# Attention and feed-forward kernel: a reordered schedule (maxima 28 tiles ahead, side jobs and loads moved), and maxima and side jobs taking four PSUM banks in turn

## The diff under test

- `LAG` goes from 26 to 28, and one more visit of maxima (`m_visit(9)`) stands before the loop.
- The tables that place the side jobs are new; in most batches they come at other visits and partly in another order.
- `ps_side` goes; `ps_m` has four banks, and maximum tiles and side jobs take them in the order in which TensorE makes them. TensorE waits for whoever last had the bank: `m_done`, or one of two counters, `act_evac` and `dve_evac`, that take the place of `side_evac`.
- A group's sums `u_sb` go to DRAM in one DMA of 128 rows in place of four of nine rows.
- On SyncE, `load_heads` stands before `store_max(4b + 1)`, `load_rden` before `store_k`, and `store_u` and `load_ffn` move; on GpSimd and VectorE some jobs change places.

```diff
-LAG = 26
+LAG = 28
 SIDE_OF = [
-    {1: ("q", 1), 5: ("k", 1), 9: ("v", 1), 13: ("w12", 1), 17: ("xnT", 2), 11: ("out0", -1), 15: ("out1", -1)},
-    {1: ("q", 1), 3: ("k", 1), 7: ("v", 1), 15: ("w12", 1), 19: ("xnT", 2), 11: ("out0", -1), 13: ("out1", -1)},
-    {2: ("q", 1), 6: ("k", 1), 10: ("v", 1), 14: ("w12", 1), 18: ("xnT", 2), 11: ("out0", -1), 13: ("out1", -1)},
+    {1: ("q", 1), 3: ("k", 1), 5: ("v", 1), 9: ("w12", 1), 13: ("out0", -1), 15: ("out1", -1), 17: ("xnT", 2)},
+    {1: ("q", 1), 3: ("k", 1), 7: ("v", 1), 11: ("w12", 1), 13: ("out0", -1), 15: ("out1", -1), 19: ("xnT", 2)},
+    {0: ("q", 1), 2: ("k", 1), 6: ("v", 1), 10: ("w12", 1), 14: ("out0", -1), 16: ("out1", -1), 18: ("xnT", 2)},
 ]
+LAST_OF = {9: ("out0", -1), 11: ("out1", -1)}
...
-SIDE_AT |= {0: ("xnT", 1), 3: ("k", 1), 5: ("w12", 0)}
+SIDE_AT |= {0: ("xnT", 1), 5: ("w12", 0), 9: ("v", 1), 13: ("w12", 1)}
...
+IN_TURN = [3] + [m % ROUND for m in range(LAG - ROUND, LAG)]
+TURN = [LAG - ROUND + n for n in range(-1, ROUND)]
+for v in range(VISITS):
+    TURN += [n + LAG for n in range(ROUND * v, ROUND * (v + 1)) if n + LAG < TILES]
+    TURN += [SIDE_AT[v]] if v in SIDE_AT else []
+TURN_OF = {what: n for n, what in enumerate(TURN) if n > 0}
+def bank_of(what):
+    if what not in TURN_OF:
+        return what % ROUND
+    return IN_TURN[TURN_OF[what] % len(IN_TURN)]
+def before_in_bank(what):
+    if what not in TURN_OF or TURN_OF[what] < len(IN_TURN):
+        return what - ROUND
+    before = TURN_OF[what] - len(IN_TURN)
+    return TURN[before] if before > 0 else None
...
-        ps_m = ctx.enter_context(nc.psum_tensor("ps_m", [P, 3, T], F32))
+        ps_m = ctx.enter_context(nc.psum_tensor("ps_m", [P, 4, T], F32))
-        ps_side = ctx.enter_context(nc.psum_tensor("ps_side", [P, T], F32))
...
+            def wait_bank(what):
+                before = before_in_bank(what)
+                if before in JOBS:
+                    pe.wait_ge(dve_evac if before[0] in OUTPUT else act_evac, left(*before))
+                elif before is not None and before >= 0:
+                    pe.wait_ge(m_done, before + 1)
...
-                if m >= ROUND:
-                    pe.wait_ge(m_done, m - ROUND + 1)
-                nc.tensor.matmul(ps_m[:, m % ROUND, :], rows(q_stack, group, i, M_ROWS)[:, c * P:(c + 1) * P],
+                wait_bank(m)
+                nc.tensor.matmul(ps_m[:, bank_of(m), :], rows(q_stack, group, i, M_ROWS)[:, c * P:(c + 1) * P],
...
+            m_visit(9)
             pe.wait_ge(start_act, len(START_EVACS))
...  GpSimd, in each batch
+                if 0 < b < B - 1:
+                    multiply_b1(b + 1)
                 split_max(4 * b + 2)
...
-                split_max(4 * b + 3)
                 if b + 2 < B:
                     inverse_std(b + 2)
                     normalise(b + 2)
+                split_max(4 * b + 3)
...  SyncE
-                for j in range(GH):
-                    sp.dma_start(u_dram[GH * g + j, :, :], u_sb[32 * j:32 * j + HD + 1, g, :]).then_inc(u_out[g], 16)
+                sp.dma_start(u_dram[GH * g:GH * g + GH, :, :].rearrange("j r t -> (j r) t"), u_sb[:, g, :]
+                             ).then_inc(u_out[g], 16)
...
                 if b > 0:
                     tiles_done(4 * b - 1)
                     load_stack(3)
-                    if not last:
-                        sp.wait_ge(side_mm, job("w12", b) + 1)
-                        load_ffn(b + 1)
                     store_u(b - 1, 3)
-                store_max(4 * b + 1)
+                if 0 < b < B - 1:
+                    sp.wait_ge(side_mm, job("w12", b) + 1)
+                    load_ffn(b + 1)
                 if b > 0:
                     load_heads(b - 1)
+                store_max(4 * b + 1)
...
                 if b > 0:
                     store_rden(b - 1)
+                    load_rden(b - 1)
                 if not last:
                     sp.wait_ge(qk_split, 4 * b + 4)
                     store_k(0)
                     store_u(b, 0)
-                if b > 0:
-                    load_rden(b - 1)
                 store_max(4 * b + 2)
```

More of the change, by code:

```diff
@@ L87 @@
 SIDE_OF = [
[3 rows of a table removed]
-]
-SIDE_AT = {first_visit(b) + v: (name, b + of) for b in range(B) for v, (name, of) in SIDE_OF[b % 3].items()
[3 rows of a table added]
+]
+LAST_OF = {9: ("out0", -1), 11: ("out1", -1)}
+SIDE_AT = {first_visit(b) + v: (name, b + of) for b in range(B)
+           for v, (name, of) in (SIDE_OF[b % 3] if b < B - 1 else LAST_OF).items()
            if 0 <= b + of < B}
-SIDE_AT |= {0: ("xnT", 1), 3: ("k", 1), 5: ("w12", 0)}
+SIDE_AT |= {0: ("xnT", 1), 5: ("w12", 0), 9: ("v", 1), 13: ("w12", 1)}
 JOBS = [SIDE_AT[v] for v in sorted(SIDE_AT)]
@@ L99, in job, with left @@
     return JOBS.index((name, b))
+OUTPUT = ("out0", "out1")
+ACT_JOBS = [name for name in JOBS if name[0] not in OUTPUT]
+DVE_JOBS = [name for name in JOBS if name[0] in OUTPUT]
+def left(name, b):
+    return (DVE_JOBS if name in OUTPUT else ACT_JOBS).index((name, b)) + 1
+IN_TURN = [3] + [m % ROUND for m in range(LAG - ROUND, LAG)]
[13 more added lines that the diff above has]
+    return TURN[before] if before > 0 else None
 START = ["xnT", "qd0", "kd0", "q", "k", "qd1", "kd1", "v", "gram", "b1T", "wo2"]
@@ L166, in build @@
         k_dram = nc.dram_tensor("k_scratch", [H, HD, NP, NP, T], F32).ap()
-        u_dram = nc.dram_tensor("u_scratch", [H, HD + 1, T], F32).ap()
+        u_dram = nc.dram_tensor("u_scratch", [H, 32, T], F32).ap()
         edge_dram = nc.dram_tensor("edge_scratch", [NP, NPAIR, T], F32).ap()
         r_dram = nc.dram_tensor("r_scratch", [H, T], F32).ap()
-        ps_m = ctx.enter_context(nc.psum_tensor("ps_m", [P, 3, T], F32))
+        ps_m = ctx.enter_context(nc.psum_tensor("ps_m", [P, 4, T], F32))
         ps_e = ctx.enter_context(nc.psum_tensor("ps_e", [P, 3, T], F32))
         ps_u = ctx.enter_context(nc.psum_tensor("ps_u", [P, T], F32))
-        ps_side = ctx.enter_context(nc.psum_tensor("ps_side", [P, T], F32))
         x0_in, x_in, ident_in, direct_in, lomask_in, qk_in, wv_in, const_in, edge_in, edge0_in, ffn_in, bias_in = map(
@@ L184, in build @@
         direct_hi, direct_done = sem("direct_hi"), sem("direct_done")
-        side_mm, side_evac = sem("side_mm"), sem("side_evac")
+        side_mm, act_evac, dve_evac = sem("side_mm"), sem("act_evac"), sem("dve_evac")
         start_split, qk_split, q_stored, k_stored = map(sem, ["start_split", "qk_split", "q_stored", "k_stored"])
@@ L211, in max_tile @@
             return m // GROUP, 2 * (t // 8) + (t % 2 ^ 1), t % 8 // 2
[L213 to L217, removed]
+        start_bank = {"xnT": ps_m[:, 3, :], "qd0": ps_e[:, 0, :], "kd0": ps_e[:, 1, :], "q": ps_m[:, 3, :],
+                      "k": ps_e[:, 2, :], "qd1": ps_e[:, 0, :], "kd1": ps_e[:, 1, :], "v": ps_m[:, 3, :],
+                      "gram": ps_e[:, 2, :], "b1T": ps_m[:, 3, :], "wo2": ps_e[:, 2, :]}
+        last_cells = [ps_e[:, 0, 0:D], ps_e[:, 1, 0:D], ps_e[:, 2, 0:D], ps_m[:, 3, 0:D]]
         def started(name):
@@ L226, in _ @@
         def _(pe):
-            def begin(name):
-                if name > 0:
-                    pe.wait_ge(side_evac, name)
+            def wait_bank(what):
[4 more added lines that the diff above has]
+                    pe.wait_ge(m_done, before + 1)
             def transpose4(bank, src):
@@ L307, in pv @@
                     else:
-                        pe.wait_ge(side_evac, job("v", b) + 1)
+                        pe.wait_ge(act_evac, left("v", b))
                 for j in range(GH):
@@ L316, in untranspose @@
                     pe.wait_ge(m_done, TILES)
+                    pe.wait_ge(act_evac, len(ACT_JOBS))
+                    pe.wait_ge(dve_evac, len(DVE_JOBS))
                 if g >= 2:
@@ L327, in side_job @@
             def side_job(name, b):
-                bank = ps_side[:, :]
-                begin(job(name, b))
+                bank = ps_m[:, bank_of((name, b)), :]
+                wait_bank((name, b))
                 if name == "xnT":
@@ L429, in _ @@
             pv(TILES // GH - 1)
-            begin(len(JOBS))
             for c in range(C):
@@ L462, in evac @@
                 act.wait_ge(side_mm, index + 1)
-                copy(dst, src).then_inc(side_evac, 1)
+                copy(dst, src).then_inc(act_evac, 1)
             def v_cells(b):
@@ L480, in evac_u @@
                 if group >= NG:
-                    act.wait_ge(u_out[group % NG], 64 * (group // NG))
+                    act.wait_ge(u_out[group % NG], 16 * (group // NG))
                 copy(u_sb[:, group % NG, :], ps_u[:, :]).then_inc(u_done, 1)
@@ L489, in evac_side @@
             def evac_side(name, b):
-                index = job(name, b)
+                index, bank = job(name, b), ps_m[:, bank_of((name, b)), :]
                 if name == "xnT":
-                    evac(index, xnT[:, b % 3, :], ps_side[:, :])
+                    evac(index, xnT[:, b % 3, :], bank)
```

(56 more changed lines are left out.)

## What the kernel has to compute

```python
x  = L0_attn_x                                   # (8, 512, 128)
xn = layernorm(x)
q, k = split_heads(xn @ Wq), split_heads(xn @ Wk)
v_r = einsum('bhnd,sd->bhns', split_heads(xn @ Wv), rope)
s  = softmax(q @ k^T / sqrt(8))                  # 8 x 16 score matrices of 512 x 512
a  = einsum('bhnt,ts->bhns', s @ v_r, rope)
attn = merge_heads(a) @ Wo + bo
ffn  = (xn[g] @ W1[g]^T + b1[g]) @ W2[g]^T + b2[g]   # one weight set per batch g
return x + attn + ffn
```

## The kernel as it stood

| | |
|---|---|
| median of 3 runs | 426.35 us (425.75 to 429.41) |
| profiled execution, its own time | 426.76 us |
| profiled execution, span | 424.9 us |
| mean granted TensorE clock | 0.988 |
| TensorE matmul busy | 399.9 us (94%) |
| VectorE busy | 343.9 us (81%) |
| ScalarE busy | 318.9 us (75%) |
| GpSimd busy | 124.3 us (29%) |
| chain that ended last | PE 76%, DMA 9%, ACT 6%, SyncE's queue 3%, POOL 2%, DVE 2% |

### Its profile

The page is one execution under the profiler, slowest core; times in us unless marked ns, Lnnn a source line. Parts: engine busy times, 40 slices in busy tenths (PEclk is TensorE's granted clock), DMA queues, the critical chain, the costliest instruction groups (busy, mean ns, idle before and its releaser), DMA issues.

```text
span 424.9 us, 7280 instructions
## 1 busy us (share of the span) xinstructions
PE 399.9 (94%) x2534; PEld 185.9 (44%) x2534; DVE 343.9 (81%) x623; ACT 318.9 (75%) x627; POOL 124.3 (29%) x189
## 2 busy tenths in 40 slices
PE   8889989999999899999999999998899989999996
PEld 5454435434453344434443355333454434443433
DVE  2998986979898877999788998898579978899612
ACT  7307876888788766988777887887579877788883
POOL 5172325043411425025420435025140351000100
PEclk9999998999999989999999999999899999999999
DMA  6563551237223461346323461334413451221000
GB/s 167 176 203 117 190 157 53 64 100 254 70 83 109 154 208 25 96 142 216 96 81 109 154 216 51 102 112 172 129 51 109 162 184 58 84 56 59 3 27 25
DMA packets 40712, 49.13 MB, mean 116 GB/s; under 512 B 6650, under 2 KB 23323, under 8 KB 40672
## 3 DMA queue, kind: packets, MB, share of 16 engines
q1 hardware_dynamic: 40676, 48.67, 37.2%
HBM read 27.48 MB, written 20.68 MB: 113 GB/s over the span
## 4 chain that ended last, share of the span: by engine, by line
PE 76%; DMA 9%; ACT 6%; SPq 3%; POOL 2%; DVE 2%; issue 1%; DVEq 0%; POOLq 0%
PE ps_u L310 27%; PE ps_e L286 23%; PE ps_m L275 11%; DMA q_stack<-max_rows 5%; ACT probs L486 4%; PE ps_side L238 3%; PE ps_side L245 2%; PE ps_side L252 2%; PE ps_e L294 2%; PE ps_side L256 1%; SPq L819 1%; DMA k_scratch<-parts 1%; PE ps_side L241 1%; DMA w2T<-in_w2t 1%; DMA k_stack<-k_scratch 1%
## 5 line engine op out<-in xcount | busy, mean ns | idle before, releaser
L560 DVE TENSOR_REDUCE negmax<-ps_m 128x1 f32<-128x512 f32 x512 | 320.1, 683 | 52.2 <-PE ps_m L275 49.4
L486 ACT ACTIVATE probs<-ps_e 128x512 f32<-128x512 f32 x512 | 268.9, 602 | 56.3 <-PE ps_e L286 56.0
L275 PE MATMUL ps_m<-k_stack,q_stack 62*128 62x512 f32 x512 | 184.8, 454 | 2.6 <-DVE k_stack L567 1.3
L286 PE MATMUL ps_e<-q_stack,k_stack 64*128 64x512 f32 x512 | 171.9, 437 | 8.9 <-DMA q_stack<-max_rows 7.9
L310 PE MATMUL ps_u<-probs,v_ones 128*32 128x512 f32 x1024 | 137.2, 608 | 0.2 <-ACT u_sb L449 0.2
L286 PEld LDWEIGHTS ps_e<-q_stack,k_stack 64*128 64x128 f32 x512 | 83.5, 187 | 120.6 <-ACT probs L486 84.3
L275 PEld LDWEIGHTS ps_m<-k_stack,q_stack 62*128 62x128 f32 x512 | 83.1, 186 | 18.1 <-DVE negmax L560 9.1
L688 POOL TENSOR_TENSOR max_parts<-negmax,ones 128x16 fp32r<-128x16 f32 x32 | 7.1, 221 | 165.5 <-DVE negmax L560 165.3
L310 PEld LDWEIGHTS ps_u<-probs,v_ones 128*32 128x32 f32 x1024 | 20.2, 108 | 38.5 <-issue 35.0
L678 POOL TENSOR_TENSOR parts<-qk_f,ones 128x512 fp32r<-128x512 f32 x14 | 14.6, 1040 | 37.6 <-ACT qk_f L449 37.6
L724 POOL TENSOR_SCALAR xn<-x_all,mv,rstd 128x128 f32<-128x128 f32 x28 | 21.9, 794 | 0.7
(11 more groups left out here) (79 smaller groups left out, 218.5 us busy)
## 6 DMA issues: line engine op xcount, KB each, us to landing
q_stack<-q_scratch SPq DMA_DIRECT2D x62, 128.0 KB, 2.5
k_stack<-k_scratch SPq DMA_DIRECT2D x62, 128.0 KB, 2.7
q_scratch<-parts SPq DMA_DIRECT2D x14, 512.0 KB, 3.8
k_scratch<-parts SPq DMA_DIRECT2D x14, 512.0 KB, 3.5
w_sb<-in_w SPq DMA_DIRECT2D x8, 256.0 KB, 3.3
w2T<-in_w2t SPq DMA_DIRECT2D x8, 256.0 KB, 3.6
u_scratch<-u_sb SPq DMA_DIRECT2D x112, 18.0 KB
heads<-u_scratch SPq DMA_DIRECT2D x7, 256.0 KB, 3.4
```

The source lines that it names most:

```text
L275: nc.tensor.matmul(ps_m[:, m % ROUND, :], rows(q_stack, group, i, M_ROWS)[:, c * P:(c + 1) * P], rows(k_stack, group, i, M_ROWS), start=Tr ...
L286: nc.tensor.matmul(ps_e[:, slot % ROUND, :], rows(k_stack, group, i, E_ROWS)[:, c * P:(c + 1) * P], rows(q_stack, group, i, E_ROWS), start ...
L486: nc.scalar.activation(probs[:, n // GH % 3, n % GH, :], ps_e[:, E_SLOTS[n] % ROUND, :], ACT.Exp, scale=float(HD) ** -0.5).then_inc(e_done, 1)
L560: nc.vector.tensor_reduce(negmax[:, group % 2, column:column + 1], ps_m[:, m % ROUND, :], AX_X, ALU.max, negate=True).then_inc(m_done, 1)
```

## A guess before measuring

TensorE was taken to set the loop's pace, idling where maxima arrive late. Gains 7.5 + 3 + 1 (SyncE) + 1.5 (bank) - 1 = 12 us gave 414.35, rounded to 414.5 us, range 407 to 422.5.

## Timing with the edit

The kernel now needs 5.4% less time.

The kernel after takes 404.12 us (median of 4 runs, 403.54 to 404.32), against 426.83 us before (median of 4, the same chip). The ratio is 0.9457, with an interval of 0.9413 to 0.9502: 22.7 us less, nearly twice what was forecast.

A forecast was written before the change was run, and what follows sets the result against it.

The forecast's parts named there:

- The sign: Whole kernel: faster by over 1%, chance 0.87; within 1%, 0.08; slower by over 1%, 0.05.
- the first mechanism: TensorE in the loop stands still where a group's maxima arrive late: 7.9 us for their DMAs, 5.9 us for GpSimd's split.
- The fourth bank: 1 to 2 us: PSUM banks: VectorE may fall a tile further behind before TensorE waits; 1 to 2 us gained, 1.5 in the sum.
- Of the 5.9 us for GpSimd perhaps half: TensorE's 3 stalls for GpSimd's split of maxima: perhaps half goes as GpSimd's order changes; 3 us in the sum.
- LAG 28 removes nearly all of the 7.9 us: TensorE's 11 stalls for maxima DMAs: two more tiles of room, about 1.3 us, remove nearly all; 7.5 us in the sum.
- `LAG` and SyncE (7.5 + 1): 7.5 us from more room for maxima DMAs, plus 1 us from SyncE's queue, freed by one store and an earlier load.
- The stores of maxima come late behind the loads of the heads: SyncE: second group's store 3 us late in seven batches, 21 us back, about 435 us; slower by over 1%, chance 0.05.
- About 1 us: Ahead of the loop: two more maxima cost about 1 us, taken off the gain.

## Looking back

### Why the prediction was wrong

**The sign and the first mechanism were right, the size was not.** The forecast was 414.5 us, within 407 to 422.5, and the kernel takes 404.1 us. The measured gain of 22.7 us has two main causes: the new order of jobs, loads and splits, 10.6 us (with it alone, and all else as before, the kernel took 416.1 us), and the fourth bank shared in turn, 9.9 us (the changed kernel with three banks for maxima and one for side jobs took 414.0 us). `LAG` 28 and the single store of sums add 2.1 us together. Between the copies of the first and the last group's sums the profiled runs give 13.3, 7.8 and 3.1 us for the three, of 24.2. Ahead of the first sums some of these runs also met a stretch at the low clock, which the whole times contain.

**"The fourth bank: 1 to 2 us" was the term furthest off; it measured 9.9.** The kernel before had a fourth bank too, kept for side jobs; the change lets the maxima have their turn on it. The step that failed: the forecast let VectorE "fall a tile further behind" and put a price on that without working out how much work the two engines have in each visit. A visit of three tiles with `pv` (the products with the values) takes TensorE about 1.9 us, and VectorE takes three times 0.63 us, 1.89 us, for its three maxima back to back. The visits without `pv` are shorter for TensorE (about 0.9 us, and a side job where there is one), and VectorE has the same three maxima in each. Two engines so nearly alike can only both be kept at work if the queue between them holds what one visit lacks and the next has over. With three banks for maxima and one kept for side jobs, a maximum and its gap took 0.721 us; with the four shared in turn it took 0.702. The chain of waits points to the third maximum's matmul of a visit, which came too early for VectorE's bank and held `pv` up (0.16 to 0.35 us in about half of the visits looked at); that these pieces add up to the whole was not shown. That the wait for VectorE was the cause is shown: with each maximum over 384 columns, 551 ns in place of 683, three banks and one took 399.4 us and four in turn 397.6, so the bank's 9.9 us fell to 1.9.

**"Of the 5.9 us for GpSimd perhaps half": the cause was named, its cost was not.** The forecast saw three stalls of TensorE for GpSimd's split of a group's maxima and took off 3 us. The split was late because work that waited for a later event stood in front of it: at 60 us a product that waited for a load of weights, at 145 and 290 us the split of the k projection. With only these three places mended in the kernel before (the k projection two visits earlier in every third batch, one load of weights earlier in batch 0) the kernel took 419.1 us, 7.6 us less. In the profiled runs the three places gave 10.5 us between the first and the last sums. A late split was followed at two of them by a late store of the same maxima (0.4 and 2.0 us), and at all three by a granted clock of 0.70 to 0.76 over some 5 us: about 1.7 us more each. So TensorE's stalls for the split (5.9 us) were little more than half of what the three places cost. The clock's part does not come in every run: between runs with the same mean clock of 0.996 the mended kernel was 5.5 to 5.8 us ahead. The forecast also put these stalls down to the groups with five tiles of room; they were groups 3, 10 and 22, with 6, 7 and 7.

**"LAG 28 removes nearly all of the 7.9 us": not by itself.** These are TensorE's 11 stalls for the DMAs that bring a group's maxima; the room is the number of tiles between the transpose of the maxima and the group's first exponential tile. The count of it was right (5, 6 or 7 before, 7, 8 or 9 after), but it is not two more for each group: those with 5 get 8, those with 6 get 9, and those with 7 keep 7. Of the 7.9 us, 5.1 us (7 stalls) were of groups with five tiles, and 2.4 us were of groups 10 and 22, with seven, behind the late split. `LAG` 28 alone took 428.1 us against 426.7: fewer stalls for the maxima's DMAs (4 for 11), longer ones, the three behind GpSimd as before, and two new ones for stacks of the next group. The idle time of these kinds was 13.8 us in both. More room does not help where the split, or SyncE's turn for the store, comes when it came: one group with eight tiles in place of five still waited 1.66 us, because the stores of sums and the load of the reciprocals took SyncE's queue until 202.5 us, and the maxima had been ready at 199.5. The new order by itself, with `LAG` as before, left 4.6 us of the 7.9. On top of the new order, `LAG` and the single store gave 2.1 us, against 8.5 forecast for `LAG` and SyncE (7.5 + 1). How the 2.1 us part between them was not tried.

**"The stores of maxima come late behind the loads of the heads" happened once.** It was the forecast's way to a slower kernel, 3 us in seven batches. In the kernel after, the timeline from 354 to 360 us (start, us, engine and line) has it, in the last batch: the copy into `max_rows` is done at 354.78 us, but SyncE first issues the two loads of the heads, and its store comes at 356.45.

```profile
354.51 0.27 ACT L491 ACTIVATE max_rows<-ps_e 32x128 f32<-32x128 f32 x1
...
355.18 0.59 SPq L880 DMA_DIRECT2D den<-u_scratch  x1
...
355.81 0.59 SPq L881 DMA_DIRECT2D heads<-u_scratch  x1
...
356.45 1.38 SPq L863 DMA_DIRECT2D q_stack<-max_rows  x2
...
359.55 0.70 PE L326 MATMUL ps_e<-q_stack,k_stack 64*128 64x512 f32 x1 [1.07 <-DMA q_stack<-max_rows]
```

TensorE idled 1.07 us there, and the granted clock in the 5 us behind it was 0.69. The list of waits has only two for these DMAs in the whole loop, 1.4 us together, so the other batches had room enough.

**The start.** "About 1 us" for the two more maxima ahead of the loop was right: the first group's sums were copied 0.93 us later (49.03 against 48.10 us).

### What to carry to other kernels

When two engines have nearly the same work, count the buffers between them: compare the time of both for each step of the loop, and not only their listed waits. A quick test is to shorten the second engine's instruction and see whether the difference between the two numbers of buffers goes. A small job on an idle engine's in-order queue is critical if something in front of it waits for a later event: look at what stands before it in that queue, not at how busy the engine is. More room ahead of a chain does not help if one of its links stands in a queue behind something that the room does not move. A stall of the pacing engine costs its own length, the stalls that follow from it, and in some runs a stretch at the low clock; so compare runs with the same mean clock, or the times between two points of the loop, before a few us are put down to a change.

### What the runs showed of the hardware

- The granted clock fell after some short stalls and not after others. In the kernel before it was 0.70 to 0.76 over some 5 us at each of the three late splits on GpSimd, where TensorE had idled 1.6 to 3.6 us; in the kernel after it was 0.69 behind a stretch of 5 us with 1.29 us idle. But it stayed at 1.00 in the kernel before behind 1.62 us idle (345 to 350 us), and with `LAG` 28 alone behind 3.5 us idle in 10 (295 to 305 us). After the same 1.28 us idle in 15 to 20 us it was 0.50 in the next 5 us in one run (three banks for maxima and one for side jobs) and 1.00 in another (the kernel after). What decides between them, these runs do not show. The windows of the kernel after, 355 to 365 us:

```profile
355.00:360.00 5.00, 3.71 (x24) 1.24 (x22) 4.94 (x8) 4.07 (x8) 0.00 (x0) 0.97 0.21 62
360.00:365.00 5.00, 5.00 (x30) 1.67 (x28) 3.05 (x6) 2.62 (x5) 0.12 (x1) 0.69 0.15 37
```

- VectorE's maximum over a PSUM bank was 683 ns for 512 columns and 551 ns for 384: 132 ns for 128 columns, 1.03 ns each, and about 155 ns beside them. The Trainium skill (VectorE: DVE Perf Modes, The perf-mode tier table) gives this operation its 1x mode only; the slope of one column in about 1 ns agrees.
- A store of sums of 128 rows, 256 KB, landed in 2.1 us (median), and took 0.32 to 0.34 us of SyncE's queue in 23 of 28 cases and 0.57 to 0.95 us in five. Four stores of nine rows took 1.35 to 2.59 us of it.
